# Float32 expert weights gathered in two halves in place of four quarters, in a kernel of attention and a mixture of experts on 8 cores

## The edit

A float32 piece (128 rows of 8192 values) is read by two gathers of 4096 columns in place of four of 2048. The tables of row indices, their constants and the bound go with it. The first load of the last piece, its semaphores (two in place of four) and TensorE's waits for it go by halves too, and GpSimd overwrites each half of the last piece once TensorE has read all of that half.

```diff
-    d_w4 = d_wffn.rearrange("r (q c) -> (r q) c", q=4)
+    d_w2 = d_wffn.rearrange("r (q c) -> (r q) c", q=2)
-    d_w5 = semn("d_w5", 4)
+    d_w5 = semn("d_w5", 2)
         def wcount(b, c):
-            return 32 + (16 if c < NCVP else 64) * b
+            return 32 + (16 if c < NCVP else 32) * b
             def load_first(c):
                 if c == 5:
-                    for q in range(4):
-                        cs = slice(q * C, (q + 1) * C)
+                    for q in range(2):
+                        cs = slice(q * 2 * C, (q + 1) * 2 * C)
                         po.dma_start(out=piece(5)[:, cs], in_=d_wffn[5 * P:6 * P, cs]).then_inc(d_w5[q], 16)
             def gather_f(b, c, q):
-                i = (b * NF + c - NCVP) * 4 + q
-                po.indirect_dma_start(target(c)[:, q * C:(q + 1) * C], None, d_w4,
-                                      bass.IndirectOffsetOnAxis(ap=s_widx4[:, i:i + 1], axis=0),
-                                      bounds_check=last_row4, oob_is_err=False).then_inc(d_w5[q] if c == 5 else d_w[c], 16)
+                i = (b * NF + c - NCVP) * 2 + q
+                po.indirect_dma_start(target(c)[:, q * 2 * C:(q + 1) * 2 * C], None, d_w2,
+                                      bass.IndirectOffsetOnAxis(ap=s_widx2[:, i:i + 1], axis=0),
+                                      bounds_check=last_row2, oob_is_err=False).then_inc(d_w5[q] if c == 5 else d_w[c], 16)
             def gather_w(b, c):
...
-                    for q in range(4):
+                    for q in range(2):
                         gather_f(b, c, q)
...
                     gather_w(b, 4)
-                    for i in range(4):
-                        po.wait_ge(p_f2, 8 * (b - 1) + 5 + i)
+                    for i in range(2):
+                        po.wait_ge(p_f2, 8 * (b - 1) + 6 + 2 * i)
                         gather_f(b, 5, i)
...
                 for hc in range(NHC):
-                    if half == 1 and hc % 2 == 0:
-                        te.wait_ge(d_w5[hc // 2], 16 * (b + 1))
+                    if half == 1 and hc % 4 == 0:
+                        te.wait_ge(d_w5[hc // 4], 16 * (b + 1))
```

More of the change, by code:

```diff
@@ L38 @@
 NTH = NTM
-NCR = 8 + 8 + NE * NTH + 64 + NBM + NBM + 1 + 4 + 1 + NW + 4 * NW
+NCR = 8 + 8 + NE * NTH + 64 + NBM + NBM + 1 + 4 + 1 + NW + 2 * NW
 def build_program():
@@ L256, in role_program @@
         s_widx = nxt("s_widx", [P, NB * NCVP], U32)
-        s_wr4 = nxt("s_wr4", [P, NB], F32)
-        s_widx4 = nxt("s_widx4", [P, NB * 4 * NF], U32)
+        s_wr2 = nxt("s_wr2", [P, NB], F32)
+        s_widx2 = nxt("s_widx2", [P, NB * 2 * NF], U32)
         s_mt = nxt("s_mt", [P, NB * NMT], F32)
@@ L270, in role_program @@
         c_b, c_bp = rtcols(NBM)[:, 0:NB], rtcols(NBM)[:, 0:NB]
-        c_p, c_pws, c_pw4, c_w128, c_w512 = rtcols(1), rtcols(4), rtcols(1), rtcols(NW), rtcols(4 * NW)
+        c_p, c_pws, c_pw2, c_w128, c_w256 = rtcols(1), rtcols(4), rtcols(1), rtcols(NW), rtcols(2 * NW)
         c_pw = c_pws[:, NCVP - 3:NCVP - 2]
@@ L1042, in vector_program @@
                              c_w128[:, 0:NCVP].unsqueeze(1).broadcast_to([P, NB, NCVP]), ALU.add).then_inc(v_widx, 1)
[L1043 to L1046, removed]
+            chain(ve.tensor_scalar(s_wr2[:], s_eb[:, 1:NB + 1], float(2 * NW * P), c_pw2, ALU.mult, ALU.add))
+            chain(ve.scalar_tensor_tensor(s_wr2[:], s_chg[:], -float(BIG), s_wr2[:], ALU.mult, ALU.add))
+            ve.tensor_tensor(s_widx2[:].rearrange("p (b c) -> p b c", c=2 * NF), s_wr2[:].unsqueeze(2).broadcast_to([P, NB, 2 * NF]),
+                             c_w256[:, 2 * NCVP:2 * NW].unsqueeze(1).broadcast_to([P, NB, 2 * NF]), ALU.add).then_inc(v_widx, 1)
             def evict_x(b):
@@ L1403, in build_program @@
     last_row = [nc.gpsimd.to_reg((NE - 1) * NCONVP[r] * P - 1) for r in range(4)]
-    last_row4 = nc.gpsimd.to_reg(4 * NE * NW * P - 1)
+    last_row2 = nc.gpsimd.to_reg(2 * NE * NW * P - 1)
     for e, engine in enumerate((nc.sync, nc.gpsimd, nc.scalar, nc.vector, nc.tensor)):
@@ L1467, in make_in_maps @@
     row = np.concatenate([e8, KX * e8, thr.reshape(-1), pre.reshape(-1), np.arange(NBM, dtype=f32)])
-    cq = np.arange(4 * NW, dtype=f32)
+    cq = np.arange(2 * NW, dtype=f32)
     rt = np.concatenate([np.broadcast_to(row[None, :], (P, row.size)),
                          P * np.arange(NBM, dtype=f32)[None, :] + jj[:, None],
-                         jj[:, None], jj[:, None] + BIG - P * np.arange(3, 7, dtype=f32)[None, :], 4 * jj[:, None] + BIG,
+                         jj[:, None], jj[:, None] + BIG - P * np.arange(3, 7, dtype=f32)[None, :], 2 * jj[:, None] + BIG,
                          np.broadcast_to(P * np.arange(NW, dtype=f32)[None, :], (P, NW)),
-                         np.broadcast_to((4 * P * (cq // 4) + cq % 4)[None, :], (P, 4 * NW))], axis=1)
+                         np.broadcast_to((2 * P * (cq // 2) + cq % 2)[None, :], (P, 2 * NW))], axis=1)
     rt = np.ascontiguousarray(rt.astype(f32))
```

## What the kernel has to compute

```python
x = x + attn(layernorm(x))      # lightning attention, 16 heads, x is (2, 4096, 2048) float32
x = x + ffn(layernorm(x))

def ffn(x, w_gate, wi_0, wi_1, wo):            # 8 experts, top 2, M = 1024
    logits = xf @ w_gate
    top_logits, top_idx = top_k(logits, 2)
    weights = softmax(top_logits)
    sorted_x = xf[token_ids]                   # tokens sorted by expert
    h0 = ragged_dot(sorted_x, wi_0, group_sizes)
    h1 = ragged_dot(sorted_x, wi_1, group_sizes)
    out = ragged_dot(silu(h0) * h1, wo, group_sizes)
    return sum over k of weights[t, k] * out[t, k]
```

## The kernel as it stood

| | |
|---|---|
| time, median of 3 runs | 1778.86 us (1777.94 to 1800.99) |
| the profiled execution's own time | 1782.71 us |
| its span on the slowest core (core 0) | 1777.9 us |
| spans of cores 1, 3, 4, 5, 7 | 1726.7, 1720.1, 1710.8, 1698.5, 1725.6 us |
| PE, DVE, ACT, POOL busy on core 0 | 80%, 35%, 20%, 40% of the span |
| float32 gathers (L547) on core 0 | 224 into `s_wo`, 112 into `s_st` |
| bfloat16 gathers (L554) on core 0 | 56 into `s_wi`, 28 into `s_st` |
| scatters (L570) on core 0 | 58 |

### Its profile

One profiled execution on the slowest core, in us unless ns is written; L12 is line 12 of the kernel. 1 busy time (PEld: TensorE's weight loads), 2 busy tenths in 40 slices (PEclk: granted clock), 3 DMA queues, 4 the chain that ended last, 5 costly groups with the idle time before them and its releaser, 6 DMA issues.

```text
span 1777.9 us, 23298 instructions; the slowest of 8 cores (1698.5 to 1777.9 us)
## 1 busy us (share of the span) xinstructions
PE 1416.9 (80%) x7652; PEld 687.2 (39%) x7774; DVE 623.6 (35%) x1401; ACT 363.3 (20%) x665; POOL 717.3 (40%) x686
## 2 busy tenths in 40 slices
PE   1789999999999477678238787877888787878886
PEld 0445555555554133333113333333333343433342
DVE  2643343344334024446423332332333333232331
ACT  1642233233233012223200101010101111101010
POOL 1001100000011112343326676767676676767654
PEclk9899999999999688888568989999899898989898
DMA  9539999999999999998287696979797796964200
GB/s 209 177 63 183 113 131 128 131 127 111 138 139 138 177 182 198 159 221 192 72 104 135 163 216 164 212 164 204 170 208 173 125 221 115 231 134 73 27 13 4
DMA packets 99603, 259.84 MB, mean 146 GB/s; under 512 B 58674, under 2 KB 59186, under 8 KB 81904
## 3 DMA queue, kind: packets, MB, share of 16 engines
q0 software_dynamic: 90800, 213.99, 71.5%
q1 hardware_dynamic: 8672, 44.19, 8.5%
HBM read 752.03 MB, written 122.97 MB: 492 GB/s over the span
## 4 chain that ended last, share of the span: by engine, by line
PE 50%; DMA 19%; another core or an unknown queue 10%; DVE 7%; issue 7%; POOL 4%; ACT 1%; DVEq 0%; SPq 0%; POOLq 0%; ACTq 0%
PE pb L1350 18%; PE pb L1145 15%; PE pb L1227 9%; DMA y<-s_xr 5%; PE pb L1368 4%; DMA s_wi<-wbd,s_widx 3%; DMA s_wo<-wout 3%; DMA s_xi__74<-xs 2%; DMA s_st<-wbd,s_widx 2%; DMA s_xr<-xs 2%; PE pb L1239 2%; DVE s_stat L805 2%; DMA s_st<-wffn_im,s_widx 1%; DVE s_wi L1079 1%
## 5 line engine op out<-in xcount | busy, mean ns | idle before, releaser
L1350 PE MATMUL pb<-s_wi,s_xgT 128*128 128x512 bf16 x1825 | 461.6, 417 | 127.5 <-DVE s_inT L1061 106.2
L1350 PEld LDWEIGHTS pb<-s_wi,s_xgT 128*128 128x128 bf16 x1856 | 193.2, 105 | 396.0 <-issue 217.7
L1145 PE MATMUL pb<-s_wkv,s_xT 128*128 128x512 bf16 x1366 | 312.9, 383 | 34.1 <-DVE s_xT L824 32.0
L547 POOL DMA_INDIRECT s_wo<-wffn_im,s_widx x224 | 222.6, 994 | 137.2 <-issue 67.5
L1079 DVE COPY s_wi<-s_st 128x2048 bf16<-128x2048 bf16 x224 | 148.3, 723 | 224.2 <-PE pb L1350 103.6
L1368 PE MATMUL pb<-s_wo,s_inT 128*128 128x512 bf16 x900 | 209.2, 384 | 18.8 <-issue 8.2
L1145 PEld LDWEIGHTS pb<-s_wkv,s_xT 128*128 128x128 bf16 x1408 | 136.1, 99 | 185.7 <-issue 38.2
L1239 PE MATMUL pb<-s_wo,s_aTa 128*128 128x512 bf16 x683 | 173.3, 410 | 38.1 <-DMA s_wo<-wout 21.7
L1227 PE MATMUL pb<-s_xT,s_wq 128*128 128x512 bf16 (+1 forms) x768 | 160.0, 364 | 7.1 <-DVE s_xT L824 5.6
L457 POOL DMA_DIRECT2D wbd<-wffn_im x42 | 22.1, 530 | 299.7 <-DMA wbd<-wffn_im 299.3
L1368 PEld LDWEIGHTS pb<-s_wo,s_inT 128*128 128x128 bf16 x928 | 89.4, 99 | 124.0 <-issue 22.7
(11 more groups left out here) (127 smaller groups left out, 1269.8 us busy)
## 6 DMA issues: line engine op xcount, KB each, us to landing
wbd<-wffn_im POOLq DMA_DIRECT2D x42, 1024.0 KB, 21.2
s_wkv<-wkv_im POOLq DMA_DIRECT2D x32, 512.0 KB, 20.8
s_xr<-xs SPq DMA_DIRECT2D x11, 1024.0 KB, 16.2
y<-s_xr SPq DMA_DIRECT2D x11, 1024.0 KB, 19.1
s_wq<-wq_im POOLq DMA_DIRECT2D x8, 1024.0 KB, 14.9
s_wo<-wout POOLq DMA_DIRECT2D x16, 512.0 KB, 43.3
s_wi<-wffn_im POOLq DMA_DIRECT2D x8, 1024.0 KB
xnd<-s_xn SPq DMA_DIRECT2D x11, 512.0 KB, 13.8
```

The source lines that it names most:

```text
L547: po.indirect_dma_start(target(c)[:, q * C:(q + 1) * C], None, d_w4, bass.IndirectOffsetOnAxis(ap=s_widx4[:, i:i + 1], axis=0), bounds_che ...
L1145: mm = te.matmul(pbank(s % 2), s_xT[:, t * C + ch * P:t * C + (ch + 1) * P], s_wkv[:, w0:w0 + 512], start=(ch == 0), stop=(ch == NCH - 1))
L1350: mm = te.matmul(pbank(i), lhs, s_wi[c][:, w0:w0 + 512], start=(ch == 0), stop=(ch == NCH - 1))
```

## Measured

The edit saved 1.0% of the run time.

| | before | after |
|---|---|---|
| median of 5 runs | 1778.86 us | 1758.16 us |
| ratio, 95% interval | | 0.990 (0.987 to 0.993) |
| core 0 and core 4, profiled execution | 1777.9, 1710.8 us | 1676.9, 1666.2 us |
| core 2 and core 6 | 1755.2, 1743.0 us | 1743.0, 1751.5 us |
| cores 1, 5, 3, 7 | 1726.7, 1698.5, 1720.1, 1725.6 us | 1694.2, 1699.4, 1727.5, 1720.2 us |

The account below looks back on a forecast made before the run. The prediction took GpSimd's gather issue to bound core 0, and core 2 to remain after 60 to 110 us saved there: 1778.9 - 22.7 = 1756.2, plus a little for coarser waits and denser traffic, 1757 us, range 1743 to 1772.

Parts of the forecast that it names:

- the price is per instruction, not per byte: GpSimd's gathers: a bfloat16 gather of 16 KB rows takes 0.99 us, as does a float32 quarter of 8 KB rows.
- all of core 0's 1777.9 us was time on GpSimd's queue: Core 0's 29 expert blocks: held by GpSimd issuing every gather, 1.30 us apart, block after block at 29.5 us.
- core 0 would gain 60 to 110 us and end at or below 1715 us: Core 0's span: from 1777.9 us, 60 to 110 us less, to about 1715 us or below, no longer slowest.
- 226 us of GpSimd's instructions: Core 0's GpSimd: six gathers of 1.30 us fewer, 7.8 us a block, up to 226 us over 29 blocks.
- not all of the instructions' time would come back: Core 0's blocks: new experts' DMA traffic is unchanged and TensorE needs most of a block, so 60 to 110 us.
- core 2 would then set the time, near 1757 us: Core 2 at 1755.2 us, waiting for new experts' weights, remains, so only 22.7 us of core 0's gain shows.
- coarser waits and denser traffic would cost a few us: Core 2: waiting for halves of the last piece, and core 0's denser traffic, may each cost a few us.

## Afterwards

### Why the number was right and half of its reason wrong

**The main cause.** With four gathers a piece, GpSimd on cores 0 and 4, which run one program, issued so many indirect DMAs (twelve float32 gathers a block) that, on one of the two, TensorE's signals to the other engines came up to 7 us late, block after block. That put this core, core 0 in the profile before, at 1777.9 us, 67 us behind core 4 with the same program. Halving the gathers ended it, and core 0 came down to 1676.9 us. The time fell by only 20.7 us, from 1778.86 to 1758.16, because cores 2 and 6 then set it (1743.0 and 1751.5 us), held by the loads of new experts. When six empty gathers a block were put back behind the halves, one core of the pair had the late signals again (1765.0 us, its twin 1726.7) and the time was that of the kernel before on the same chip, ratio 0.999 (0.996 to 1.002). When GpSimd was given plain adds of nearly the same length instead, both ended at 1723.1 and 1711.9 us, and the time kept its gain, ratio 0.992 (0.989 to 0.995).

**That the price is per instruction, not per byte: right.** Half gathers with rows of 16 KB take 0.99 us as quarters of 8 KB did, also where nothing is moved, and 1.30 us from start to start. The Trainium skill, "Perfetto Trace Analysis", section "What 'DMA-bound' means", lists this as one kind of DMA-bound kernel: the issuing engine's track is solid with DMA slices, and such a slice is the writing of descriptors, not the moving of data. The trace agrees: 0.99 us for a gather that moves nothing.

**That all of core 0's 1777.9 us was time on GpSimd's queue: wrong.** This is the step that failed: the prediction held core 0 by GpSimd's instructions alone, block after block at 29.5 us, with GpSimd "hardly idle". At 25 of 28 blocks GpSimd itself waited some 2.5 us for a late signal, and TensorE stood idle for 4.1 and 4.3 us before the two blocks looked at. The queue's own price shows on core 4, which had no late signals and went from 1710.8 to 1666.2 us, 44.6 us; with the queue filled by adds, on another chip, both cores were at 1712 to 1723 us. By that estimate, had only the queue been in play, cores 0 and 4 would have stood below core 2's 1755.2 us, and the change would have brought nothing in the metric. The other 56 us of core 0's 101 (101.0 - 44.6) are put down to the late signals by this difference; measured on one chip, the same core took 1765.0 us with empty gathers and 1711.9 with adds, 53 us apart, and its twin 1726.7 and 1723.1. With them goes part of the clock: the 63 matmuls of a block took 16.80 us after a gap of 4.14 us and 13.98 without, and the granted clock from 1055 to 1640 us rose from 0.91 to 0.95. The sign to look for stood in the table of the cores: two cores with one program, 67 us apart.

**That core 0 would gain 60 to 110 us and end at or below 1715 us: right in size**, 101 us and 1676.9, and in part by luck: the range was a guess below 226 us of GpSimd's instructions, and those alone brought 44.6 us on core 4, less than its lower end. That not all of the instructions' time would come back was right: gathering the float32 pieces below the last whole, two gathers fewer a block, left core 0 at 1696.8 us and the time at 1757.1.

**That core 2 would then set the time, near 1757 us: right**, with core 6 beside it; this is why 1758.16 us came out near 1757, and any gain above some 25 us on core 0 would have given the same. Cores 2 and 6 took 1743.0 and 1751.5 us, 1755.2 and 1743.0 before. From the start of their experts' blocks to the end they needed 571 and 577 us, 573 and 580 before (1755.2 - 1182, 1743.0 - 1163 before; 1743.0 - 1172, 1751.5 - 1175 after): nothing there changed, only the start moved. What holds them is the loading of new experts: with those loads left out they took 1667.5 and 1668.3 us.

**That coarser waits and denser traffic would cost a few us: not seen.** With halves on cores 0 and 4 alone, cores 2 and 6 took 1729.1 and 1731.1 us against 1732.8 and 1729.4 with the kernel before on that chip, so the denser traffic cost them nothing that shows. For the coarser waits, on the chip of the adds, cores 2 and 6 with halves (and empty gathers on cores 0 and 4) had medians of 1748.8 and 1752.3 us in six executions, and with quarters, in the kernel before, 1752.0 and 1754.8 in ten. Both are the same within their scatter.

### What to carry to other kernels

A gather that moves nothing costs its issuer as much as one that moves 2 MB; where it is issued for every block, count instructions, not bytes, and make each larger as long as the issuing engine is what the others wait for. When two cores with the same program and the same amount of work differ by several per cent, find out why before you price a change by the slower one: here the difference, and not the load common to both, was what the change removed. And a gain on the slowest core is worth at most its distance to the next, some 22.7 us (1777.9 - 1755.2) of 101 here.

### What the runs showed of the hardware

With 12 float32 gathers a block (or 6 and 6 empty ones), waits of other engines for TensorE ended up to 7 us after TensorE's recorded end: on core 0 in the profile of the kernel before, on core 4 in those with empty gathers. Eight quarters a block brought them too, on core 1 beside core 0 (214 us) and, with halves on core 4 beside it, on core 5 (257 and 525 us in two profiles). In no profile did both dies have more than 50 us of them; the most on a core with halves and nothing added was 37 us (core 4, one profile). They ended near the time that GpSimd's run of issues paused: in the block shown, GpSimd's last issue before the pause ended at 1078.16 us, and VectorE, ScalarE and GpSimd went on at 1079.19, 1080.18 and 1080.67. Adds that fill the queue as long (2.55 against 2.60 us with their half) don't bring them. That it takes DMA issues, and many of them, is shown. What in the issuing delays the signals, and why one of two equal cores has it and the other not, stays open, and so does whether the signal or the end of TensorE's work itself is late, as the profile models the ends of matmuls.

Leaving out the weight loads of cores 2 and 6 made cores 3 and 7 faster by 67 and 57 us, and core 3's rate rose from 257 to 313 GB/s from 1300 to 1450 us. The Trainium skill, "HBM Reference", section "Specifications (TRN2)", says that the two cores of a pair share the bandwidth of one HBM domain. The direction of this run agrees (257 to 313 GB/s); whether cores 2 and 3 are such a pair, and whether HBM or another shared path was the limit, wasn't tried.
